# A macaron block in one program: work reordered where its three stages meet and at its end

## What was changed

Six things move; the amount of arithmetic stays.

1. First network: the high and low halves of the attention's three weights are made in steps 5 to 8, one in each, and no longer in steps 18 and 19. The statistics of tile 3 (`aggregate`), the low half of the feature weights, and the first couplings of tiles 4 and 5 go behind the last rotation (step 22). The first couplings of tiles 6 and 7 go into the projections, behind the finishing of tiles 4 and 5. The feature bias and the last couplings of tiles 4 and 5 go behind the layer norm of the attention's first tile, and behind its first low parts.
2. In both networks `shift` and `finish` of tiles 0 to 3 are split in halves over two steps.
3. Second network: the first couplings of tiles 4 to 7 move behind the last rotations (steps 22 and 23). The shifts of tiles 4 to 7 start one step later, behind the gelus. There are two arrays of shifted rows in place of one, and four sets of gains in place of two.
4. The last tile is stored in two halves.
5. The second network's negated weights, its statistics of the first 16 blocks, and its normalised first two tiles are made within the attention, during its last block (`next_moments`, `next_rows`).
6. Matmuls that only keep PE busy (`fill`) are added at the first seam and at the attention's step 1, and fewer stand at the attention's end; the four at the start of the second network go.

```diff
+        def starting_arrays(scope):
+
+            return dict(w1_neg=sb("ffn2_w1_neg", [P, D1], F32, scope),
+                        y_next=sb("ffn2_y_next", [P, TILES_B, MCH, TILE], F32, scope),
+                        moments=sb("ffn2_moments", [P, NBLK, 2], F32, scope),
+                        std=sb("ffn2_std", [P, NBLK], F32, scope), rstd=sb("ffn2_rstd", [P, NBLK], F32, scope))
+
+        def ffn(name, first, last, stage=None, start=None):
...
+            WEIGHT_STEPS = (5, 6, 7)
+
+            finished_at = {}
+            for t in range(TILES_B):
+                n = order.index((t, CYCLES - 1)) + 4
+                finished_at[n], finished_at[n + 1] = [(t, range(0, 2))], [(t, range(2, BLK_T))]
+            if last:
+
+                whole = range(BLK_T)
+                finished_at.update({JOBS + 1: [(4, range(0, 2))], JOBS + 2: [(4, range(2, BLK_T)), (5, whole), (6, whole)],
+                                    JOBS + 3: [(7, whole)]})
+
+
+            couplings_at = {order.index((t, 1)) + 3: [t] for t in range(TILES_B)}
+            if first:
+                couplings_at[JOBS - 2] = [4, 5]
+            else:
+                couplings_at.update({JOBS - 2: [4, 5], JOBS - 1: [6, 7]})
...
+                STARTED = 2 if start else 0
+                start = start or {}
+                w1_neg = start["w1_neg"] if start else sb(name + "_w1_neg", [P, D1], F32, scope)
                 yz = sb(name + "_yz", [P, TILES_B, 2, MCH, TILE], F32, scope)
 
-                y_next = sb(name + "_y_next", [P, TILES_B, MCH, TILE], F32, scope)
+                y_next = start["y_next"] if start else sb(name + "_y_next", [P, TILES_B, MCH, TILE], F32, scope)
...
-                gains = sb(name + "_gains", [P, 2, 5, BLK_T], F32, scope)
-                shifted = sb(name + "_shifted", [P, BLK_T, DM], F32, scope)
+                GAINS = TILES_B if last else 2
+                gains = sb(name + "_gains", [P, GAINS, 5, BLK_T], F32, scope)
+                SHIFTS = 2 if last else 1
+                shifted = sb(name + "_shifted", [P, SHIFTS, BLK_T, DM], F32, scope)
...
+                            if tile >= STARTED:
+                                pe.wait_ge(xn_ready, tile + 1 - STARTED)
...
-                        else:
-                            fill(4)
                         turn_normed(0)
-                        pe.wait_ge(w_ready, 1)
+                        if not start:
+                            pe.wait_ge(w_ready, 1)
...
                             if first and n == JOBS + 2:
+                                fill(2, ps1[:, 1, :])
                                 stage["first_keys"](pe)
                             if 3 <= n < JOBS + 3:
                                 gate_product(n - 3)
                             if first and n == JOBS + 1:
+                                fill(3, ps1[:, 1, :])
                                 stage["first_turn"](pe)
...
-                            if first and n == 20:
+                            if first and n == 24:
...
-                        def shift(tile):
+                        def shift(tile, blocks=range(BLK_T)):
 
                             act.wait_ge(gains_done, tile + 1)
-                            if tile > 0:
-                                act.wait_ge(final_done, 2 * BLK_T * tile)
-                            for i in range(BLK_T):
-                                old, new = quarters(source(tile * BLK_T + i)), quarters(shifted[:, i, :])
+                            if tile >= SHIFTS:
+                                act.wait_ge(final_done, 2 * BLK_T * (tile + 1 - SHIFTS))
+                            for i in blocks:
+                                old, new = quarters(source(tile * BLK_T + i)), quarters(shifted[:, tile % SHIFTS, i, :])
                                 for at, bias in ((slice(0, None, 3), 3), (slice(1, 3), 4)):
                                     nc.scalar.activation(new[:, at, :], old[:, at, :], ACT.Identity,
-                                                         bias=gains[:, tile % 2, bias, i:i + 1],
-                                                         scale=gains[:, tile % 2, 0, i:i + 1]).then_inc(shift_done, 1)
+                                                         bias=gains[:, tile % GAINS, bias, i:i + 1],
+                                                         scale=gains[:, tile % GAINS, 0, i:i + 1]).then_inc(shift_done, 1)
...
+                            if first and n in WEIGHT_STEPS:
+                                stage["weights_high"](act, WEIGHT_STEPS.index(n))
                             if first and n == 18:
-                                stage["weights_high"](act)
-                            if n >= 4 and order[n - 4][1] == CYCLES - 1 and not (first and order[n - 4][0] >= TILES_B):
-                                shift(order[n - 4][0])
+                                stage["features_high"](act)
+                            for tile, blocks in finished_at.get(n, []):
+                                shift(tile, blocks)
...
-                            statistics_of(*parts[0])
-                            negate_weights()
-                            deviations(0)
-                            for tile in range(TILES_B):
+                            for tile in range(STARTED, TILES_B):
...
-                            if 3 <= n < JOBS + 3 and order[n - 3][1] == 1:
-                                first_couplings(n - 3)
-                            if 3 <= n < JOBS + 3 and order[n - 3][1] == 2 and not (first and order[n - 3][0] >= TILES - 2):
+                            for tile in couplings_at.get(n, []):
+                                if first and tile == TILES_B:
+                                    dve.wait_ge(final_done, 2 * BLK_T * TILES_B)
+                                    stage["aggregate"](dve, TILES_B - 1)
+                                    stage["features_low"](dve)
+                                first_couplings(order.index((tile, 1)))
+                            if first and n == JOBS:
+                                stage["reciprocals"](dve, 0)
+                                stage["normalise"](dve, 0)
+                                stage["feature_bias"](dve)
+                                stage["normalise"](dve, 1)
+                            if first and n == JOBS + 1:
+                                stage["x_lows"](dve, 0)
+                                for tile in range(TILES_B, TILES - 2):
+                                    last_coupling(order.index((tile, CYCLES - 1)))
+                            if 3 <= n < JOBS + 3 and order[n - 3][1] == 2 and not (first and order[n - 3][0] >= TILES_B):
                                 last_coupling(n - 3)
                             if n == GLOBAL_STEPS[1][-1] + 1:
                                 base_of(1)
                             if first and n == 14:
                                 stage["prepare"](dve)
-                            if first and n == 19:
-                                stage["weights_low"](dve)
-                            if first and n == 21:
-                                stage["feature_bias"](dve)
-                            if first and n == JOBS + 1:
-                                stage["reciprocals"](dve, 0)
-                                stage["normalise"](dve, 0)
-                                stage["normalise"](dve, 1)
-                            if n >= 4 and order[n - 4][1] == CYCLES - 1 and not (first and order[n - 4][0] >= TILES_B):
-                                finish(order[n - 4][0])
-                                if first:
-                                    dve.wait_ge(final_done, 2 * BLK_T * (order[n - 4][0] + 1))
-                                    stage["aggregate"](dve, order[n - 4][0])
+                            if first and n - 1 in WEIGHT_STEPS:
+                                stage["weights_low"](dve, WEIGHT_STEPS.index(n - 1))
+                            for tile, blocks in finished_at.get(n, []):
+                                finish(tile, blocks)
+                                if first and blocks[-1] == BLK_T - 1 and tile < TILES_B - 1:
+                                    dve.wait_ge(final_done, 2 * BLK_T * (tile + 1))
+                                    stage["aggregate"](dve, tile)
...
                                 if tile < TILES - 2:
+                                    first_couplings(order.index((tile + 2, 1)))
                                     last_coupling(order.index((tile + 2, CYCLES - 1)))
...
-                                sp.wait_ge(final_done, 2 * BLK_T * (k + 1))
-                                sp.dma_start(out_blocks[:, k * BLK_T:(k + 1) * BLK_T, :],
-                                             finals[:, k % 2, :, :]).then_inc(stored[k % 2], 16)
-                            for done in stored:
-                                sp.wait_ge(done, 16 * TILES // 2)
+
```

(96 more changed lines are left out.)

7 lines of the change are left out of this document (3 added, 4 removed).

## The computation

```python
def ffn(x):                                   # on the layer norm of x
    gf = global_net(x.mean(axis=1))           # gelu, gelu, sigmoid; one value per batch
    out = x
    for _ in range(3):                        # three cycles
        tf = coupling_net(out)                # gelu(@w1+b1), gelu(@w2+b2), gelu(@w3+b3), sigmoid(@w4+b4): 256-256-128-64-1
        coupling = 0.1 + adaptive_range * (0.7 * gf + 0.3 * tf - 0.5) * 2.0
        o_r, o_i, p_r, p_i = split(out, 4)
        out = out + coupling * concat([p_r, -p_i, -o_r, o_i])
    return out

x = x + 0.5 * ffn(layernorm(x))
x = x + attention(layernorm(x))               # 16 heads of 16, 24 random features, window of 128, output projection
x = x + 0.5 * ffn(layernorm(x))
```

## Where the time went without the edit

| what | value |
|---|---|
| median of 3 runs | 1125.48 us (1124.81 to 1130.87) |
| the profiled execution, time / span of the trace | 1123.53 us / 1121.4 us |
| PE busy, share of the span | 1028.7 us, 92% |
| DVE busy | 740.4 us, 66% |
| ACT busy | 665.5 us, 59% |
| mean granted clock of PE, share of full speed | 0.971 |
| first network, about | 0 to 185 us |
| projections and attention, about | 185 to 940 us |
| second network, about | 940 to 1121 us |

### Its profile

One profiled execution on the slowest core, in us unless ns is written; L12 is line 12 of the kernel. 1 busy time (PEld: TensorE's weight loads), 2 busy tenths in 40 slices (PEclk: granted clock), 3 DMA queues, 4 the chain that ended last, 5 costly groups with the idle time before them and its releaser, 6 DMA issues. The chain is left out here.

```text
span 1121.4 us, 41901 instructions
## 1 busy us (share of the span) xinstructions
PE 1028.7 (92%) x18125; PEld 681.2 (61%) x18125; DVE 740.4 (66%) x1705; ACT 665.5 (59%) x1321; POOL 177.9 (16%) x212
## 2 busy tenths in 40 slices
PE   5999978999889999999999999999999998999983
PEld 3454444444457777777777677777777775454441
DVE  6286896997457566666756575666667554186696
ACT  3786876765454545545464545455454634686886
POOL 2400000333331121212112211212121110000000
PEclk9999988999989999999999999999999999999987
DMA  6000000545621111112111111111121100000112
GB/s 233 1 1 1 1 1 1 183 176 211 217 54 33 42 37 34 45 27 51 28 42 37 45 33 42 36 33 46 27 51 27 27 4 1 0 1 1 37 39 76
DMA packets 86630, 55.62 MB, mean 50 GB/s; under 512 B 54320, under 2 KB 78896, under 8 KB 85296
## 3 DMA queue, kind: packets, MB, share of 16 engines
q1 hardware_dynamic: 85920, 52.68, 15.5%
q10 hardware_dynamic: 528, 0.26, 0.1%
HBM read 27.50 MB, written 25.17 MB: 47 GB/s over the span
## 5 line engine op out<-in xcount | busy, mean ns | idle before, releaser
L2037 DVE TENSOR_TENSOR feats<-pair,gmask 128x1024 f32<-128x1024 f32 x120 | 147.0, 1225 | 130.4 <-PE pair L1681 130.4
L1920 ACT ACTIVATE probs<-pair 128x1024 f32<-128x1024 f32 x120 | 121.6, 1013 | 133.9 <-PE pair L1762 133.9
L2017 DVE TENSOR_REDUCE neg_max<-pair 128x4 bf16<-128x640 f32 (+1 forms) x128 | 103.6, 810 | 45.9 <-PE pair L1633 36.0
L365 PE MATMUL ffn_ps<-ffn_act,packed 128*128 128x512 f32 x192 | 100.9, 650 | 0.0
L1509 POOL TENSOR_TENSOR qf_low<-qf,qf_high 128x512 f16<-128x512 f32 x32 | 37.3, 1166 | 367.4 <-ACT qf_high L1905 367.4
L327 PE MATMUL ffn_ps<-xn_ch,packed 128*128 128x512 f32 x192 | 92.4, 604 | 0.0
L1681 PE MATMUL pair<-qf_high,kf_high 32*128 32x128 f16 x992 | 90.1, 215 | 2.2 <-DVE v_ext L1988 0.9
L1681 PE MATMUL pair<-qf_low,kf_high 32*128 32x128 f16 x992 | 89.7, 214 | 0.0
L1681 PE MATMUL pair<-qf_high,kf_low 32*128 32x128 f16 x992 | 89.7, 214 | 0.0
L1708 PE MATMUL ps_local<-probs,v_ext 128*32 128x128 f32 x1984 | 68.7, 279 | 9.7 <-ACT probs L1920 7.9
L1708 PE MATMUL ps_global<-feats,v_ext 128*32 128x128 f32 x1984 | 73.8, 277 | 0.3
(11 more groups left out here) (262 smaller groups left out, 2480.6 us busy)
## 6 DMA issues: line engine op xcount, KB each, us to landing
log_blk<-log_k SPq DMA_DIRECT2D x31, 256.0 KB, 3.1
x_tok<-L_attn_x_dram SPq DMA_DIRECT2D x8, 512.0 KB, 8.3
k_strips<-qk_split SPq DMA_DIRECT2D x32, 128.0 KB, 2.3
q_strips_high<-qk_split SPq DMA_DIRECT2D x32, 128.0 KB, 2.3
q_strips_low<-qk_split SPq DMA_DIRECT2D x32, 128.0 KB, 2.3
log_k<-ffn_yz SPq DMA_DIRECT2D x4, 1024.0 KB, 4.2
log_k<-ffn_y_next SPq DMA_DIRECT2D x4, 1024.0 KB, 4.2
k_mix<-k_strips SPq DMA_DIRECT2D x32, 128.0 KB, 2.6
```

The lines of the kernel that those rows point to most:

```text
L365: nc.tensor.matmul(ps2[:, :], w2[:, k, :], act1[:, k, :], start=(k == 0), stop=(k == MCH - 1)).then_inc(l2_done, 1)
L1920: nc.scalar.activation(probs[:, g, :, :, :].rearrange("p h s q -> p (h s q)"), src.rearrange("p h s q -> p (h s q)"), ACT.Exp)\
L2017: nc.vector.tensor_reduce(neg_max[:, ROWS * rows:ROWS * (rows + 1), GS * half:GS * (half + 1)], pairs[Q_PAIR[g]][:, :, :].rearrange("p b ( ...
L2037: m = nc.vector.tensor_tensor(feats[:, g, :, :, :].rearrange("p h s q -> p h (s q)"), src.rearrange("p h s q -> p h (s q)"), flat(gmask[:, ...
```

## On the chip

The edit saved 1.3% of the run time.

| kernel | median, us | lowest to highest | runs |
|---|---|---|---|
| before, beside it | 1125.14 | 1119.86 to 1130.87 | 4 |
| changed | 1110.58 | 1106.71 to 1112.21 | 4 |

The ratio is 0.9869, with a 95% interval of 0.9835 to 0.9903: 14.7 us off, between 10.9 and 18.6. The profiled execution took 1110.22 us, with a span of 1108.0 us (before: 1123.53 and 1121.4).

What follows compares the result with a forecast made beforehand. The prediction took VectorE to set the pace where the change acts, with TensorE waiting; 5 + 2.5 + 3 + 1 + 0.5 = 12 us off 1125.5 gave 1113.5 us, range 1106 to 1119.

Steps and rivals of the forecast that it cites:

- VectorE sets the pace, TensorE waits for it: Late in both networks: VectorE nearly full (first network 9.79 and 9.60 of 10 us), TensorE waiting at a lowered clock.
- The first term: Late first network: moving side work out removes 6.8 us of TensorE idle time, partly returned; net gain 5 us.
- The return: Projections: part of the first network's gain is lost because two first couplings go there; no separate size given.
- The strongest way to no gain: Projections: VectorE's moved work only postponed, clock low near seams, time near 1122 us; within 0.5% had chance 0.08.
- The second network's start: From the attention's end to the first transposes: normalising moved ahead of the last addition, net gain 2.5 us.
- The wait that went: Second network's start: transposes no longer wait for statistics, root and rows, some 3.3 us.
- The cost of 0.8 us: Attention's end: normalising placed ahead of the last addition holds that end back by an estimated 0.8 us.
- The second network's end: Late second network: gains of 3 us from gelu lags, about 1 us from shifts, some 0.5 us from the store.
- 3 us for gelus that waited for rotations: Second network's end: ScalarE's gelu waited 1.76 us for a coupling-delayed rotation; with earlier such lags, 3 us gained.
- 1 us for the chain of shifts: Second network's end: four shifts of 3.2 us each lose gaps like one of 0.74 us, about 1 us gained.
- 0.5 us for the store: Second network's end: halving the last store gives some 0.5 us.
- the 12 us of the sum: Whole kernel: 5 + 2.5 + 3 + 1 + 0.5 = 12 us off 1125.5 us.

## Review

### Why the prediction was right

The prediction was 1113.5 us (1106 to 1119), faster; the kernel took 1110.58 us, with a ratio of 0.9869 (0.9835 to 0.9903), some 14.7 us less than before. The main cause is the order of work in three places, on VectorE above all: side work that stood ahead of the operations which the next engine waits for was moved behind them or to an earlier stage, so that the first network's last rotation began 6.9 us sooner, the second network's first transposes came 3.46 us sooner after the attention, and its end took 4.5 us less. Done alone in the kernel before, the three parts took off 6.8 us (first network), 4.6 us (start of the second network) and 5.0 us (its end); together 16.4 us, against 14.7 us for all at once. So they add up, within the width of the intervals (about 2 to 3 us each).

1. **"VectorE sets the pace, TensorE waits for it" held.** In the late jobs of the first network the changed kernel's VectorE is just as full, 9.79 and 9.52 us of 10, but its last rotation begins at 166.87 us instead of 173.79 us, 6.9 us sooner. All eight traces take 53.97 or 53.98 us from the first rotation to the one near 110 us, though some of them make the weight halves in that stretch: there they cost nothing. From that rotation to the last the kernel before takes 63.36 us and the changed kernel 56.84 us, and the 6.5 us between them add up from rows: with the first couplings put back behind the rotations it takes 60.6 us (3.75 us more); with weight halves and statistics put back 61.5 us (4.6 us more); the kernel before has, ahead of its last rotation, the feature bias of 0.55 us and a wait for a gate of 0.46 us (1.0 us); and the halved finishing costs 2.85 us, since VectorE then waits 4.25 us for ScalarE's shifts ahead of a rotation (16.22 us from one rotation to the next in each of the five traces with the halves, 13.37 us in each of the three without). 3.75 + 4.6 + 1.0 - 2.85 = 6.5 us. So in the first network the halving, a piece of the change, loses time up to there.

2. **The first term, 5 us net, was about right: 6.8 us measured alone (3.8 to 9.6); its working was partly luck.** It was sized by TensorE's idle time of 6.8 us between 150 and 170 us, less a return in the projections for two couplings. The changed kernel's TensorE still idles 2.95 + 0.73 = 3.7 us in these windows, so the likeness of 6.8 us to the rotation's 6.9 us is chance: what went is VectorE's work, as counted above. The gain stays because the moved work fills time in which VectorE had waited: from its last rotation to the network's last gate it was busy 11.54 of 18.94 us, and is now busy 15.49 of 16.46 us. The return is not shown. From the last gate to the attention's first `probs` the kernel before takes 126.5 us and the changed kernel 127.9 us; with the couplings put back (none in the projections) it is 125.4 us, but with only the weights and statistics put back, which leaves two couplings in the projections, it is 125.5 us too, and kernels with the code of the kernel before in this stretch take 125.4 to 126.6 us.

3. **The strongest way to no gain did not come about.** It had VectorE falling behind in the projections by as much as it had gained, with the clock low near the seams, where two stages meet. Of a lead of 9.4 us at the last gate 8.0 us were left at the attention's first `probs` and 5.3 us at the seventh; these sizes are rough, since the traces of three kernels with the same old first network lie 3.5 to 5 us apart at these marks. The matmuls that were added to keep the clock up were no cause of the gain either: without the eight of them it stood at 0.86 to 0.96 instead of 1.00 after the first network, and the kernel took 1109.9 us, the same, with the first `probs` at 311.26 us instead of 311.20 us. The Trainium skill, TensorE: Matmul & The Clock Gate, "What's actually happening", says that the throttled state is the default and that activity releases it; the trace agrees, 1.00 with the matmuls and 0.86 without them between 170 and 180 us. By that rule alone one would add such matmuls to gain time; here they gained none. What the clock's own rise between 160 and 170 us (0.67 to 0.97, and 0.99 without the added matmuls) is worth was not tested. The sum in point 1 needs no term for it; the 2.5 us by which the stretch from the last rotation to the last gate shrank (18.94 to 16.46 us) may hold some of it, since the same old code took 17.05 us in a trace whose clock was 0.90 there and 18.94 us in one at 0.82.

4. **The second network's start was sized too small: 2.5 us predicted, 3.46 us measured.** From the attention's last `ctx` operation to the first transposes the kernel before needs 7.87 us, and 4.41 us with the start made within the attention, alike in every trace with it. The wait that went was sized right: from the start of the block of instructions to the transposes the kernel before needs 3.32 us, for statistics, a table load, the root, the reciprocals and the rows, and some 3.3 us were predicted. The cost of 0.8 us was the part that failed. The last addition does come 0.65 us later (3.21 us after `ctx` instead of 2.56 us), but that did not hold the new block back: it begins 4.41 us after `ctx`, before it was 4.55 us. In the kernel before it began 0.30 us after the eight matmuls that keep TensorE busy, which ended 0.8 us after VectorE; now there are five, and it begins 0.31 us after VectorE's last statistics. That the block waits for whichever engine ends last is read from these rows, and no run tests it alone.

5. **The second network's end came out at the sum predicted by luck.** Predicted were 3 us for gelus that waited for rotations, 1 us for the chain of shifts and 0.5 us for the store, 4.5 us. Measured in the trace, past the lead that the first transposes had already (8.9 us): the first of the last shifts begins 1.4 us sooner, the chain of 32 shifts is 2.4 us shorter (12.6 instead of 15.0 us), the end of the store 0.7 us; 4.5 us. One term came out at half and another at more than double. The last gate gained much more, 6.9 us, but it was no longer what ends last: in the kernel before two groups of eight shifts, 3.2 us each, stood ahead of it on ScalarE, and now they stand behind it. Then ScalarE's shifts, some 0.39 us each and 32 in a row, set the end: the chain of work that ended last lies on them from 1092 us on.

Of the difference between the 12 us of the sum and the 14.7 us measured 1 us is from the start; the rest lies within the interval (10.9 to 18.6 us), and no run here resolves it. How much of the first network's lead survives the attention isn't settled either: 5.3 us at the seventh `probs` in the changed kernel's trace, 7.8 us with the first network's part alone, on the same instructions in this stretch.

### What to carry to other kernels

When an engine is full in a stretch and another waits for it, list what stands in its queue ahead of the operation that is waited for, and move what nobody needs yet; its busy share needn't fall for the time to fall. Look for the time in which that engine waits later on, and let the moved work fall there: VectorE had 7.4 us of it between the first network's last rotation and its last gate. Where the next stage's queue is full as well, the piece may have to be paid there; the traces here don't resolve that price. Look at each piece of a change by itself: splitting the finishing of tiles in halves cost 2.85 us ahead of one rotation, hidden in a change that gained. At a last stage, look for what ends last once the first chain is shortened: here the last gate came 6.9 us sooner and the last `finish` 3.8 us, because the shifts on ScalarE that had stood ahead of that gate then stood behind it.

### What was not expected of the hardware

TensorE's granted clock fell at different places on the same instructions, and that moves the total by several us. In the attention's first blocks the changed kernel and the kernel with the first network's part alone execute the same work, the second some 0.7 us sooner, and their windows (the first fence is the changed kernel, the second the other) differ:

```profile
310.00:320.00 10.00, 8.01 (x193) 5.29 (x194) 5.69 (x11) 3.36 (x6) 2.63 (x3) 0.71 0.27 67
320.00:330.00 10.00, 9.90 (x137) 6.46 (x137) 3.11 (x7) 6.32 (x15) 2.16 (x2) 0.60 0.22 50
```

```profile
310.00:320.00 10.00, 8.06 (x176) 5.57 (x177) 5.44 (x11) 2.69 (x5) 2.63 (x3) 0.70 0.23 58
320.00:330.00 10.00, 9.29 (x222) 6.39 (x222) 4.67 (x7) 7.01 (x15) 3.69 (x4) 0.96 0.28 70
```

The second has its clock back within the second stretch, and gets through more matmuls (222 against 137): a lead of 7.8 us against 5.3 us afterwards, where they had been 8.7 and 8.0 us. With the couplings put back, the lead of 4.6 us turned into a lag of 0.3 us in the middle of the attention, where it has the same instructions as the kernel before; 3.4 of the 4.9 us went between 620 and 645 us, in these windows:

```profile
610.00:620.00 10.00, 9.58 (x223) 7.27 (x229) 5.49 (x11) 4.98 (x10) 1.17 (x1) 1.00 0.08 18
620.00:630.00 10.00, 8.74 (x192) 6.25 (x192) 7.09 (x19) 4.54 (x11) 2.63 (x3) 0.79 0.21 54
630.00:640.00 10.00, 9.49 (x144) 6.24 (x140) 3.79 (x9) 4.81 (x12) 1.16 (x1) 0.70 0.07 15
```

and the kernel before at the same work, which it reaches 4.6 us later:

```profile
614.60:624.60 10.00, 9.58 (x223) 7.26 (x229) 5.50 (x11) 4.97 (x10) 1.17 (x1) 1.00 0.09 21
624.60:634.60 10.00, 8.39 (x221) 5.88 (x219) 7.85 (x20) 5.12 (x11) 2.63 (x3) 1.00 0.21 51
```

TensorE was at 9.58 of 10 us in both, then at 8.74 and 8.39, and the clock dropped in one execution and not in the other. So a stage's own length between two marks (7.87 or 4.41 us at the second network's start, alike in every trace with the same code) tells a change of some us far better than the total of one execution.
